# Attention: two preparation banks, two banks for turned scores, and another order of VectorE's work in a slot

**Trace summary.** The page is one execution under the profiler, slowest core; times in us unless marked ns, Lnnn a source line. Parts: engine busy times, 40 slices in busy tenths (PEclk is TensorE's granted clock), DMA queues, the critical chain, the costliest instruction groups (busy, mean ns, idle before and its releaser), DMA issues. The chain is left out here.

```text
span 1029.4 us, 18105 instructions
## 1 busy us (share of the span) xinstructions
PE 855.9 (83%) x6059; PEld 647.9 (63%) x6059; DVE 534.3 (52%) x1392; ACT 325.8 (32%) x941; POOL 265.0 (26%) x409
## 2 busy tenths in 40 slices
PE   2788887888887876879999999999429999999996
PEld 1356666666666664325466589989417777777774
DVE  2354555555555553578731223333135887787762
ACT  1124444444444443300101111222112544444452
POOL 8000100000100002000047000000044876777652
PEclk9979999999999998889999999999857999999998
DMA  6676555665555612973001027878632222222200
GB/s 177 172 175 169 159 130 143 161 165 146 159 131 130 148 21 66 413 216 83 1 17 36 13 72 230 278 246 265 224 89 63 72 76 76 85 62 85 64 6 13
DMA packets 104314, 129.63 MB, mean 126 GB/s; under 512 B 35417, under 2 KB 82939, under 8 KB 104127
## 3 DMA queue, kind: packets, MB, share of 16 engines
q1 hardware_dynamic: 100352, 123.36, 42.2%
q0 software_dynamic: 3072, 5.06, 2.0%
q10 hardware_dynamic: 816, 0.26, 0.1%
HBM read 91.35 MB, written 39.59 MB: 127 GB/s over the span
## 5 line engine op out<-in xcount | busy, mean ns | idle before, releaser
L401 DVE TENSOR_REDUCE neg_max<-psum 112x1 f32<-112x375 f32 x256 | 133.0, 542 | 134.9 <-PE psum L496 134.3
L347 ACT ACTIVATE probsT<-psum 125x448 f32<-125x448 f32 x192 | 97.4, 546 | 103.8 <-PE psum L508 103.6
L496 PE MATMUL psum<-k_pack,q_pack 96*112 96x376 f32 x256 | 106.2, 421 | 4.9 <-DMA q_pack<-q_parts_dram 3.1
L1410 POOL TENSOR_TENSOR x_less<-x3n,bd_rows 112x256 f32<-112x256 f32 x128 | 95.3, 780 | 4.2 <-DVE x3n L1615 4.2
L508 PE MATMUL psum<-q_pack,k_pack 98*125 98x224 f32 x384 | 82.2, 274 | 0.2 <-ACT probsT L347 0.2
L1373 POOL DMA_INDIRECT expert_rows<-expert_results,slot x32 | 33.7, 1055 | 186.7 <-issue 186.7
L296 POOL TENSOR_TENSOR x_bo<-x_all,bo_rows 112x256 f32<-112x256 f32 x16 | 11.7, 729 | 271.5 <-DVE x_all L420 271.5
L479 PE MATMUL psum<-ctxT,wk 128*128 128x375 f32 x128 | 55.3, 560 | 26.6 <-DVE k_parts L392 14.8
L1485 ACT ACTIVATE diff<-diff 112x256 f32<-112x256 f32 x128 | 51.8, 407 | 73.3 <-DVE diff L1622 73.3
L488 PE MATMUL psum<-wv,ctxT 128*125 128x256 f32 x192 | 53.2, 400 | 23.0 <-DVE v_sb L406 22.4
L508 PEld LDWEIGHTS psum<-q_pack,k_pack 98*125 98x125 f32 x384 | 69.3, 188 | 3.6 <-issue 0.5
(11 more groups left out here) (280 smaller groups left out, 1744.3 us busy)
## 6 DMA issues: line engine op xcount, KB each, us to landing
k_pack<-k_parts_dram SPq DMA_DIRECT2D x48, 375.0 KB, 5.9
k_parts_dram<-k_parts SPq DMA_DIRECT2D x16, 750.0 KB, 4.3
w1e<-in_L_ffn_ew SPq DMA_DIRECT2D x20, 512.0 KB, 4.0
w3e<-in_L_ffn_ew SPq DMA_DIRECT2D x20, 512.0 KB, 4.9
w2e<-in_L_ffn_ew SPq DMA_DIRECT2D x20, 512.0 KB, 5.8
ctx_sb<-in_ctx SPq DMA_DIRECT2D x16, 375.0 KB
ctxT_dram<-ctxT SPq DMA_DIRECT2D x16, 375.0 KB, 5.5
ctxT_c<-ctxT_dram SPq DMA_DIRECT2D x16, 375.0 KB, 3.2
```

The lines of the kernel that those rows point to most:

```text
L347: act.activation(probsT[:, n // UNITS_Q % QUADS, n % UNITS_Q], turned_bank(n), ACT.Exp).then_inc(exp_ready, 1)
L401: dve.tensor_reduce(neg_max[:, r % 2, h:h + 1], score_bank(n)[:, 0:S], AX, ALU.max, negate=True).then_inc(rowmax_ready, 1)
L496: pe.matmul(score_bank(n)[:, 0:SE], q_pack[0:PACK, r % RING, h // PER_GROUP, h % PER_GROUP], k_pack[0:PACK, r % RING, h // PER_GROUP], sta ...
L1410: pool.tensor_tensor(x3_less[:, e], x3n[:], w.bd2_rows[:, e], ALU.subtract).then_inc(s["x3_less_ready"], 1)
```

**Starting point.**

- median of the timed runs: 1029.12 us
- profiled execution, its own time: 1031.36 us
- its span: 1029.4 us
- attention stage: about 0 to 385 us
- TensorE busy, 200 to 230 us: 25.58 us at granted clock 1.00
- VectorE busy, 200 to 230 us: 16.38 us
- ScalarE busy, 200 to 230 us: 13.04 us
- DMA share, 200 to 230 us: 0.72
- TensorE waits in L464, 100 to 380 us: 4.4 us ("issue")
- TensorE waits in L460, 100 to 380 us: 2.0 us (for the copy of ctxT)

**Task.**

```
x = x + attention(layernorm(x), ctx_1024)
Q = q @ Wq + b_q ; K = ctx @ Wk + b_k ; V = ctx @ Wv + b_v     # 16 heads of 16
scores = Q K^T / sqrt(16)
P = softmax(scores)
attention = (P V) @ Wo + b_o
# after it: a routed feed-forward block (16 experts, 2 per row), a second
# attention block and a feed-forward block with one adapter per batch
```

**Patch.** Preparation items alternate between two banks (4 and 5) and turned scores go from three banks to two; the output bank moves from 5 to 6. An item's fill waits for the copy of the item two before it, and for the low parts up to there; the two true dependences that the shared bank had covered (queries on the copied rows, keys on the copied context) are waited for by name. In VectorE's slot the low part, the bias addition to values, the normalising and the residual come first, and both maxima after them.

```diff
-    ST_BANKS = 3
+    ST_BANKS = 2
+    PREP_BANKS = 2
...
-        OUT_BANK = 5
-        PREP_BANK, VALUE_BANK = 6, 7
+        OUT_BANK, VALUE_BANK = 6, 7
...
+        def prep_bank(r, k):
+            return psum[:, 4 + ITEM_NO[r, k] % PREP_BANKS]
...
+                    LOWS_BEFORE[item_batch(b, k), k] = sum(1 for _, j in list(ITEM_NO)[:1 - PREP_BANKS] if j in LOW_OF)
...
             def fill_item(r, k):
 
-                wait(pe, prep_copied, ITEM_NO[r, k])
-                wait(pe, low_ready, LOW_NO[r, k])
+                bank = prep_bank(r, k)
+                wait(pe, prep_copied, ITEM_NO[r, k] - PREP_BANKS + 1)
+                wait(pe, low_ready, LOWS_BEFORE[r, k])
...
                 elif k == QP:
+                    pe.wait_ge(prep_copied, ITEM_NO[r, XNT] + 1)
...
+                    pe.wait_ge(prep_copied, ITEM_NO[r, CTX1] + 1)
                     g = k - K0
...
             # VectorE, one slot
                     if j == 0 and is_batch(b):
                         add_bv(b, CC - 1)
-                    heads = heads_of(b, j)
-                    for n in heads[0:1]:
-                        row_max(n)
                     if item_of(b, j - 1) and j - 1 in LOW_OF:
                         low_part(item_batch(b, j - 1), j - 1)
-                    for n in heads[1:2]:
-                        row_max(n)
+                    if j - 1 in VALUES_AT and is_batch(b + 1):
+                        add_bv(b + 1, VALUES_AT[j - 1])
                     if j == TURN_AT and is_batch(b - 1):
                         norm_attn(b - 1)
                     if j == PROJECT_AT + 1 and is_batch(b - 1):
                         add_residual(b - 1)
+                    for n in heads_of(b, j):
+                        row_max(n)
                     if j == PROJECT_AT + 2 and is_batch(b - 1):
                         dve.wait_ge(x1_ready, b)
                         ln_next.tile_stats(dve, x_all, b - 1)
-                    if j - 1 in VALUES_AT and is_batch(b + 1):
-                        add_bv(b + 1, VALUES_AT[j - 1])
```

More of the change, by code:

```diff
@@ L166, in is_batch @@
             return 0 <= b < B
-        ITEM_NO, LOW_NO = {}, {}
+        ITEM_NO, LOW_NO, LOWS_BEFORE = {}, {}, {}
         for b in range(FIRST_BODY, B + 1):
@@ L322, in copy_item @@
             def copy_item(r, k):
+                bank = prep_bank(r, k)
                 act.wait_ge(prep_filled, ITEM_NO[r, k] + 1)
                 if k == XNT:
-                    ins = act.activation(xnT[:].rearrange("p k t -> p (k t)"), psum[:, PREP_BANK, 0:KD * T], ACT.Copy)
+                    ins = act.activation(xnT[:].rearrange("p k t -> p (k t)"), bank[:, 0:KD * T], ACT.Copy)
                 elif k == QP:
@@ L328, in copy_item @@
                     for g in range(KD):
-                        ins = act.activation(q_parts[:, 0, g], psum[:, PREP_BANK, g * T:(g + 1) * T], ACT.Identity, bias=bq_scaled[:, g:g + 1])
+                        ins = act.activation(q_parts[:, 0, g], bank[:, g * T:(g + 1) * T], ACT.Identity, bias=bq_scaled[:, g:g + 1])
                 elif k == MAXT:
                     wait(act, m_stored, 16 * r)
-                    ins = act.activation(m_parts[:, 0], psum[0:H, PREP_BANK, 0:T], ACT.Copy)
+                    ins = act.activation(m_parts[:, 0], bank[0:H, 0:T], ACT.Copy)
                 elif k in (CTX0, CTX1):
@@ L335, in copy_item @@
                     wait(act, ctxT_stored[r % RING], 16 * (r // RING))
-                    ins = act.activation(ctxT[:, r % RING, k - CTX0], psum[:, PREP_BANK, 0:S], ACT.Copy)
+                    ins = act.activation(ctxT[:, r % RING, k - CTX0], bank[:, 0:S], ACT.Copy)
                 else:
@@ L339, in copy_item @@
                     g = k - K0
-                    ins = act.activation(k_parts[:, 0, g], psum[:, PREP_BANK, 0:S], ACT.Identity, bias=bk[:, g:g + 1])
+                    ins = act.activation(k_parts[:, 0, g], bank[:, 0:S], ACT.Identity, bias=bk[:, g:g + 1])
                 ins.then_inc(prep_copied, 1)
@@ L385, in low_part @@
                     for g in range(KD):
-                        ins = dve.scalar_tensor_tensor(out=q_parts[:, 1, g], in0=psum[:, PREP_BANK, g * T:(g + 1) * T], scalar=bq_scaled[:, g:g + 1],
+                        ins = dve.scalar_tensor_tensor(out=q_parts[:, 1, g], in0=bank[:, g * T:(g + 1) * T], scalar=bq_scaled[:, g:g + 1],
                                                        in1=q_parts[:, 0, g].bitcast(F32), op0=ALU.add, op1=ALU.subtract)
                 elif k == MAXT:
-                    ins = dve.tensor_tensor(m_parts[:, 1], psum[0:H, PREP_BANK, 0:T], m_parts[:, 0].bitcast(F32), ALU.subtract)
+                    ins = dve.tensor_tensor(m_parts[:, 1], bank[0:H, 0:T], m_parts[:, 0].bitcast(F32), ALU.subtract)
                 else:
                     g = k - K0
-                    ins = dve.scalar_tensor_tensor(out=k_parts[:, 1, g], in0=psum[:, PREP_BANK, 0:S], scalar=bk[:, g:g + 1],
+                    ins = dve.scalar_tensor_tensor(out=k_parts[:, 1, g], in0=bank[:, 0:S], scalar=bk[:, g:g + 1],
                                                    in1=k_parts[:, 0, g].bitcast(F32), op0=ALU.add, op1=ALU.subtract)
@@ L459, in fill_item @@
                     for c in range(CC):
-                        ins = pe.transpose(psum[:, PREP_BANK, c * SK:(c + 1) * SK], ctx_sb[:, r % 2, c, half * P:(half + 1) * P], ident[0:SK, 0:SK])
+                        ins = pe.transpose(bank[:, c * SK:(c + 1) * SK], ctx_sb[:, r % 2, c, half * P:(half + 1) * P], ident[0:SK, 0:SK])
                 elif k == XNT:
@@ L463, in fill_item @@
                     for half in range(KD):
-                        ins = pe.transpose(psum[:, PREP_BANK, half * T:(half + 1) * T], xn[:, half * P:(half + 1) * P], ident[0:T, 0:T])
+                        ins = pe.transpose(bank[:, half * T:(half + 1) * T], xn[:, half * P:(half + 1) * P], ident[0:T, 0:T])
                 elif k == MAXT:
                     pe.wait_ge(rowmax_ready, H * (r + 1))
-                    ins = pe.transpose(psum[0:H, PREP_BANK, 0:T], neg_max[:, r % 2], ident[0:T, 0:T])
+                    ins = pe.transpose(bank[0:H, 0:T], neg_max[:, r % 2], ident[0:T, 0:T])
                 elif k == QP:
+                    pe.wait_ge(prep_copied, ITEM_NO[r, XNT] + 1)
                     if r == 0:
@@ L472, in fill_item @@
                         for kd in range(KD):
-                            ins = pe.matmul(psum[:, PREP_BANK, g * T:(g + 1) * T], wq[:, kd, g * P:(g + 1) * P], xnT[:, kd], start=kd == 0, stop=kd == KD - 1)
+                            ins = pe.matmul(bank[:, g * T:(g + 1) * T], wq[:, kd, g * P:(g + 1) * P], xnT[:, kd], start=kd == 0, stop=kd == KD - 1)
                 else:
@@ L476, in fill_item @@
                         pe.wait_ge(qk_loaded, QK_DMAS * 16)
+                    pe.wait_ge(prep_copied, ITEM_NO[r, CTX1] + 1)
                     g = k - K0
                     for kd in range(KD):
-                        ins = pe.matmul(psum[:, PREP_BANK, 0:S], wk[:, kd, g * P:(g + 1) * P], ctxT[:, r % RING, kd], start=kd == 0, stop=kd == KD - 1)
+                        ins = pe.matmul(bank[:, 0:S], wk[:, kd, g * P:(g + 1) * P], ctxT[:, r % RING, kd], start=kd == 0, stop=kd == KD - 1)
                 ins.then_inc(prep_filled, 1)
```

**Estimate beforehand.** TensorE was taken to bound the attention stage, by its work and short waits. Removed waits of at most 58 us over 16 bodies, less 16 x 0.8 us coming back, left 45 us: 984 us, between 972 and 1000 us.

**Outcome.** Change in run time: -5.8%.

The changed kernel takes 971.0 us (median of four runs, 966.64 to 973.79) against 1029.32 us for the kernel before on the same chip. The ratio is 0.9419, with a 95% interval of 0.9391 to 0.9446: 58 us or 5.8% less. The forecast direction was right; the time lies 1 us under the range of 972 to 1000 us.

What follows compares the result with a forecast made beforehand.

Steps and rivals of the forecast that it cites:

- Where the waits are: TensorE in attention bodies: waits for bias addition, second keys, turned maxima, queries' input and context, 46.2 us in 280 us.
- What a wait is worth: TensorE's path in attention: removed waits valued at 3.6 us per body, over 16 bodies at most 58 us.
- What comes back: Attention bodies: new waits at the first key item and in the DRAM chain return 16 x 0.8 us.
- a new wait of the first keys on ScalarE's copy: Second slot: ScalarE's copies and exponentials in a row make the first key item wait some 0.4 us.
- packs of queries that come too late: Queries' chain through DRAM: slack of about 1 us before the first scores goes, 0.4 us of new wait.
- The count of bodies: Attention stage: gain and loss per body taken over 16 bodies, 58 - 16 x 0.8 = 45 us.
- The way to the other side: Attention's 128 slots: TensorE waits some 0.5 us each for exponential or maximum, 64 against 58 us, 1036 us; slower 0.04.

**Why the direction was right and the size too small.**

**The main cause.** TensorE stood idle several times in every body of the attention stage (a body is the work on one batch, in eight slots), because VectorE's small work that it waited for stood behind row maxima, and because all preparation items shared one bank. The end of one body in the kernel before shows the first: VectorE, then TensorE.

```profile
220.61 0.55 DVE L401 TENSOR_REDUCE neg_max<-psum 112x1 f32<-112x375 f32 x1 [1.40 <-PE psum L496]
221.08 0.56 DVE L386 SCALAR_TENSOR_TENSOR q_parts<-psum,bq_scaled,q_parts 128x112 fp32r<-128x112 f32 x2
221.56 0.54 DVE L401 TENSOR_REDUCE neg_max<-psum 112x1 f32<-112x375 f32 x1
222.01 0.41 DVE L406 TENSOR_TENSOR v_sb<-psum,bv_rows 125x256 f32<-125x256 f32 x1
...
222.48 1.13 PE L488 MATMUL psum<-wv,ctxT 128*125 128x256 f32 x4 [1.41 <-DVE v_sb L406]
```

The bias addition (222.01 us) frees the bank for the last values, and two maxima and a low part come before it. With VectorE's order changed alone the kernel took 984.9 us, with the banks alone 993.1 us, where the kernel before took 1032.2 us beside them; both together bring the ratio 0.942. The two overlap: each by itself removes the waits of the turned maxima and of the queries' input (0.93 and 0.55 us by either). Only the order removes the wait of the last values (1.34 us, with 0.31 us one slot earlier), and only the banks remove those of the second keys (1.21 us) and of the second context half (0.40 us). Free of late packs, the body fell from 22.01 to 17.44 us.

The Trainium skill (Perfetto Trace Analysis, under Matmuls in Optimizing Tensor Performance) says that independent matmul groups should rotate through different PSUM banks, so that one group's evacuation overlaps the next group's matmuls. The trace agrees: two preparation banks, without the new order, took the body from 22.01 to 19.07 us. But the larger single share came from the order in which VectorE evacuates, with the one bank kept.

**Where the waits are (right).** The prediction took TensorE as the limit and named the waits for the bias addition, the second keys, the turned maxima, the queries' input and the context. None of them is shown any more in the steady bodies of the trace after. From 200 to 230 us TensorE is busy for 29.12 us against 25.58.

**What a wait is worth (the step that failed).** The prediction valued the removed waits at their shown idle time, 3.6 us per body and "at most 58 us" in all. Measured, the removed waits gave more. In one body near 200 us the shown waits add up to 3.72 us (0.19, 0.98, 0.78, 0.36 and 1.41 us), and the slots that held them, with one more, became 4.74 us shorter; 0.15 us came back at the first keys and 0.02 us in the first slot, and the body fell by 4.57 us, from 22.01 to 17.44 us. For the second keys, 0.98 us were shown and the slot became 1.21 us shorter. The timelines say why. Before:

```profile
208.60 0.26 PE L508 MATMUL psum<-q_pack,k_pack 98*125 98x224 f32 x1
209.84 1.50 PE L479 MATMUL psum<-ctxT,wk 128*128 128x375 f32 x4 [0.98 <-DVE k_parts L392]
```

The matmul ahead ends at 208.86 us, and the keys start at 209.84 us and take 1.50 us. With two banks, VectorE's order kept, they start at 208.93 us, 0.16 us before the matmul ahead of them ends at 209.09 us, and take 1.43 us. So 0.98 + 0.16 + 0.07 = 1.21 us. The ends of matmuls are modelled by the profile, so the 0.16 us are a reading of its ends; the 1.21 us are from starts alone. In the same way 0.78 us shown for the turned maxima were worth 0.93 us, 0.36 us for the queries' input were worth 0.55 us, and 0.19 us for the second context half were worth 0.40 us.

In the slot of the queries 0.31 us came back although no wait is shown there. Before, VectorE and TensorE:

```profile
218.80 0.42 DVE L406 TENSOR_TENSOR v_sb<-psum,bv_rows 125x256 f32<-125x256 f32 x1
...
218.17 1.05 PE L473 MATMUL psum<-xnT,wq 128*128 128x112 f32 x8
219.27 1.13 PE L488 MATMUL psum<-wv,ctxT 128*125 128x256 f32 x4
```

The second values start at 219.27 us, 0.05 us after the bias addition of the first values ends (219.22 us) and 0.05 us after the matmuls ahead end by the profile. With the order alone they start 0.17 us before the end of the matmuls ahead (215.96 against 216.13 us) and take 1.04 us. So this was a wait too, for the same bias addition, of which the profile shows nothing. The one exception is the last values, 1.41 us shown and 1.34 us gained, since they still start 0.08 us after the matmul ahead has ended (217.67 to 217.75 us with the order alone).

The Trainium skill (TensorE: Matmul & The Clock Gate, under the step-by-step of a matmul) says that the drain of one matmul overlaps the fill of the next in a stream and that an isolated one cannot hide it. The 0.15 to 0.23 us beyond the shown idle time agree with it in direction; no run here isolates how much of them is drain.

**What comes back (right in kind).** The prediction took off 0.4 us per body for a new wait of the first keys on ScalarE's copy. Against the kernel before, the slot of the first keys became 0.15 us longer (2.31 to 2.46 us with the banks alone). The new order by itself shortened that slot to 2.15 us, and with both it is 2.47 us; so the second bank costs 0.32 us there once the order is new. The prediction took off another 0.4 us for packs of queries that come too late. That mechanism came as forecast: the packs were placed near 11.2 us after the store of the queries, and in the body from 205.26 us on they were there after 11.18 us. From the fourth store of queries to the last, the body averages 17.84 us (81.60 to 295.71 us, 12 bodies), and without most of the packs' bytes 17.45 us (82.49 to 291.89 us), so this term was 0.4 us in the steady bodies, as estimated. With the bytes taken away the kernel took 962.0 us.

**The count of bodies.** The prediction took the gain 16 times over, 2.8 us net each. By the stores of queries, the 13 bodies from the third store to the last gave 52.5 us (284.22 us for them before, 231.69 us after), 4.04 us each; the start of the stage gave 5.6 us, and the last bodies lost 0.8 us (49.3 us from the last store to the last residual before, 50.1 us after). Sum: 57.3 us, where 45 us were forecast. That the time lies only 1 us outside the range is owed in part to this: had all 16 bodies given 4.04 us, it would have been 65 us.

**The way to the other side (did not come).** It was feared that two banks for turned scores, and maxima taken last, would make TensorE wait 0.5 us per slot, 64 us against the 58 us. (From 1029 us that is 1035 us; the prediction has 1036 us.) With two banks for turned scores alone the ratio was 0.9986 (0.9967 to 1.0005), and after the change TensorE waits 0.6 us in the whole stage for exponentials and 2.0 us for maxima. That TensorE's small job at the end of each slot covers VectorE's maxima fits this, but no run takes the job away.

**What to carry to other kernels.**

Where an engine drains short results for TensorE beside long work of its own that TensorE needs only a round later, the short results go first: one reordering here was worth 4.6% without any memory. A second bank for the shared small items was worth 3.7% alone and 1.2% of the time before on top of the order (ratio 0.9419 against 0.9541). Four waits of TensorE between two groups that would otherwise follow at once were worth 0.15 to 0.23 us more than their shown idle time here, and one was worth 0.31 us and not shown at all. And when the body gets shorter, the DMA chain through DRAM that used to fit has to be priced against the new length: here 12.2 us were allowed and 11.2 us needed from the store of the queries to the first scores on them, and the change used up the difference.

**What the runs showed of the hardware that had not been expected.**

A single late load can cost about twice its wait. In the last batches of the changed kernel, the packs come late once more, and the clock then falls. The timeline of TensorE and windows (the granted clock is the third number from the end):

```profile
306.42 0.65 PE L502 MATMUL psum<-k_pack,q_pack 96*112 96x376 f32 x1 [2.83 <-DMA q_pack<-q_parts_dram]
```

```profile
300.00:305.00 5.00, 3.41 (x21) 2.45 (x19) 3.54 (x9) 2.54 (x6) 0.72 (x1) 1.00 1.02 183
305.00:310.00 5.00, 3.58 (x50) 3.22 (x54) 1.36 (x3) 0.80 (x2) 0.00 (x0) 0.60 0.02 5
310.00:315.00 5.00, 5.00 (x31) 4.19 (x24) 2.77 (x6) 1.63 (x3) 0.00 (x0) 0.72 0.02 6
315.00:320.00 5.00, 5.00 (x74) 4.36 (x73) 3.66 (x9) 2.84 (x6) 0.00 (x0) 1.00 0.00 0
```

TensorE stood still for 2.83 us, and the granted clock, 1.00 until then (2.4 GHz), averaged 0.60 and 0.72 in the next two stretches of 5 us, which means 1.2 GHz for part of each. Of these 10 us the share withheld is 0.40 x 5 + 0.28 x 5 = 3.4 us. The kernel with VectorE's order alone shows the same once more, after a wait of 2.75 us that ended at 321.70 us:

```profile
320.00:325.00 5.00, 3.29 (x42) 2.93 (x46) 1.36 (x3) 0.80 (x2) 0.22 (x1) 0.61 0.04 8
325.00:330.00 5.00, 5.00 (x39) 4.27 (x31) 2.77 (x6) 1.63 (x3) 0.00 (x0) 0.71 0.02 7
```

In the kernel before, the wait for packs in this place was 1.94 us (ended at 364.81 us), and the clock stayed at 1.00. With the lighter packs (the changed kernel, seven eighths of the bytes of two of the three key blocks left out) there was no wait in the same place:

```profile
300.00:310.00 10.00, 10.00 (x141) 8.65 (x141) 7.27 (x18) 4.58 (x10) 0.73 (x1) 1.00 0.02 5
```

The clock stayed at 1.00, and the time from the last store of queries (291.89 us) to the last residual (336.2 us) was 44.3 us in place of 50.1 us, 5.8 us less. The wait is 2.83 us of it, and about 3.0 us are left, as much as the wait itself; that they are the slow clock's fits the 3.4 us, but is by subtraction. The stage ended 9.6 us earlier with the lighter packs (345.8 to 336.2 us): 5.8 us from this one place and 4.7 us from the steady bodies (12 x 0.39 us), less 0.9 us by which the fourth store came later. In the first 80 us the mean granted clock was 0.74 to 0.79 in the three profiled kernels with two preparation banks and 0.89 to 1.00 in the three with one; what this cost was not isolated.
